# An adaLN block with a selective scan and routed experts: one region per expert, 71 tiles, weights carried in the rows, and another form of the last segment's input

## What was changed

- The early six segments and the last two had a table of tokens of their own, each with up to seven tiles of padding: 55 + 23 = 78 tiles. Now all have one region per expert. A first table lists 41 tiles that the early segments have filled whole; a second one, made once all tokens are routed, lists the other 30: what is left of the early tokens, then the rest. 71 tiles in all.
- The routing weight is written into a column of the token's row. The evicted result is multiplied by it, so the combine only adds: two transposes into the same place in PSUM, straight from the loaded results.
- Six of the eight combines run among the last tiles (four before), and two after them.
- The clears of the table are spread over the eight segments, eight pieces in each.
- The scatters of rows go one at a time, in gaps 9, 12, ..., 30, instead of in pairs in gaps 9, 14, 20 and 26.
- The transpose of delta's first half moves from gap 22 to 24, and VectorE's product with it from gap 24 to 25.
- In the last segment, ScalarE scales the identity by B (128 columns) instead of `duT` (256 columns), GpSimd has no share of it, and TensorE multiplies `duT` with that diagonal matrix instead of transposing.

```diff
-SHARED_TILES, LAST_TILES = tiles_for(SHARED), tiles_for(1)
-TILES = SHARED_TILES + LAST_TILES
-MIX_STEP = SHARED_TILES + 6
+FULL_TILES = EARLY * SEQ * TOPK // P - SPARE_TILES
+OLD_TILES = EARLY * SEQ * TOPK // P + SPARE_TILES
+TILES = NTOK * TOPK // P + SPARE_TILES
+MIX_STEPS = (64, 65, 67, 68, 70, 71)
...
 def pool_chunks(k):
     s = k // NSTATE
-    return 1 + k % 2 if s < 2 else k % 2 if s == SEGS - 1 else 1
+    return 1 + k % 2 if s < 2 else int(s < SEGS - 1)
...
+                    for e in range(2):
+                        clear(s, 2 * ((group_ - 2) % per_seg) + e)
...
             for t in range(TILES):
-                if t == SHARED_TILES:
-                    sp.wait_ge(group[1], GROUP_STEPS)
+                if t == FULL_TILES:
+                    sp.wait_ge(group[1], GROUP_STEPS[1])
...
                 load(t)
-                if t == SHARED_TILES + 8:
-                    results_given(SHARED_TILES)
+                if t == MIX_STEPS[0] - 1:
+                    results_given(OLD_TILES)
                     sp.wait_ge(summed, STEPS * HALVES)
-                    for h in range(GATH_SLOTS // CS):
-                        load_results(h)
-                if t in (SHARED_TILES + 16, SHARED_TILES + 20):
-                    load_results((t - SHARED_TILES) // CS)
+                if t + 1 in MIX_STEPS:
+                    load_results(MIX_STEPS.index(t + 1))
             results_given(TILES)
-            for h in range(SHARED_SEGS, SEGS):
+            for h in range(len(MIX_STEPS), SEGS):
                 load_results(h)
...
-                if f is not None and gap in (9, 14, 20, 26):
+                if f is not None and 9 <= gap and gap % 3 == 0:
                     if gap == 9:
                         scatter_ready(f)
-                    for j in range(TOPK):
-                        scatter(f, (9, 14, 20, 26).index(gap), j)
+                    scatter(f, (gap - 9) // 3 // TOPK, (gap - 9) // 3 % TOPK)
...
-                if gap in (22, 26):
-                    a = (gap - 22) // 4
+                if gap in (24, 26):
+                    a = (gap - 24) // 2
                     turns(f"dT{a}", "FB", f + 1, delta[:, f % 2, a, :])
...
+                    if s < SEGS - 1:
+                        last = turn(db(k, a)[:, c * P:(c + 1) * P], S[:, k % S_SLOTS, c, a * P:(a + 1) * P])
+                    else:
+                        last = product(db(k, a)[:, c * P:(c + 1) * P], duT[:, s % 2, c, a * P:(a + 1) * P],
+                                       S[:, k % S_SLOTS, c, 0:P])
...
-                    for c in range(CH // SEG):
-                        last = turn(PM[:, c * P:(c + 1) * P], mix[:, h % SEG * (CH // SEG) + c, :])
+                for c in range(CS):
+                    for j in range(TOPK):
+                        last = turn(PMX(h)[:, c * P:(c + 1) * P], gath[:, at * CS + c, j, :], start=j == 0)
...
+                        nc.scalar.activation(S[:, k % S_SLOTS, c, 0:P], ident[:, :], ACT.Identity,
+                                             scale=BT[:, s % 2, c, n:n + 1]).then_inc(scaled_act, 1)
...
-                if gap in (24, 27):
-                    a = (gap - 24) // 3
+                if gap in (25, 27):
+                    a = (gap - 25) // 2
                     dve.wait_ge(filled[f"dT{a}"], f + 1)
...
+                V.tensor_copy(row_weight[:, at:at + 1], xs[:, slot, HID + 1:HID + 2]).then_inc(places_read, 1)
...
-                    V.tensor_copy(ob[:, slot, :], PO(par)).then_inc(o_read, 1)
+                    V.tensor_scalar(ob[:, slot, :], PO(par), row_weight[:, at:at + 1], None, ALU.mult).then_inc(o_read, 1)
...
-                    V.tensor_tensor(mix[:, c, :], gath[:, m % GATH_SLOTS, 0, :], wsel[:, b, 0, c:c + 1].to_broadcast([P, HID]),
-                                    ALU.mult).then_inc(mixed, 1)
-                    V.scalar_tensor_tensor(mix[:, c, :], gath[:, m % GATH_SLOTS, 1, :], wsel[:, b, 1, c:c + 1],
-                                           mix[:, c, :], ALU.mult, ALU.add).then_inc(mixed, 1)
```

More of the change, by code:

```diff
@@ L74, in adaln_kernel @@
     c_rows = nc.dram_tensor("c_rows", (SEGS * NSTATE, BANK), fp32, kind="Internal").ap()
-    token_rows = [nc.dram_tensor(f"token_rows{k}", (n, ROW), fp32, kind="Internal").ap()
-                  for k, n in enumerate(EXPERTS * region + SPARE_TILES * P for _, _, region, _ in GROUPS)]
+    token_rows = nc.dram_tensor("token_rows", (EXPERTS * REGION + SPARE_TILES * P, ROW), fp32, kind="Internal").ap()
     results = nc.dram_tensor("results", (TOPK * NTOK + TILES * P, HID), fp32, kind="Internal").ap()
@@ L246, in adaln_kernel @@
                              "y_out", "x1_ready"))
[L247 to L250, removed]
+        route, prob_exp, chosen_ready, places_ready, place = (
+            sem(n) for n in ("route", "prob_exp", "chosen_ready", "places_ready", "place"))
+        cleared = [sem(f"cleared{f}") for f in range(SEGS)]
+        group = [sem(f"group{g}") for g in range(2)]
         written = [sem(f"written{g}") for g in range(SEG)]
@@ L265, in adaln_kernel @@
         SETUP = 15
[L266 to L271, removed]
+        TABLE_GAP = 9
+        TABLE_STEPS = ((0, 1, 5, 7, 11, 12, 13, 14, 15, 16, 17, 18), (0, 1, 3, 6, 10, 11, 12, 14, 16, 17, 18, 19))
+        GROUP_STEPS = tuple(steps[-1] for steps in TABLE_STEPS)
+        MOD_STEPS = 26
         CONSTS = 9
@@ L290, in places, with tile_schedule @@
             return tuple(f if 0 <= f < SEGS else None for f in (front, inner_, tail_))
-        SHARED_SEGS = SHARED * SEG
+        EARLY_SEGS = EARLY * SEG
         def routed(window):
             return window - 2 if 0 <= window - 2 < SEGS else None
[L298 to L304, removed]
+        def tile_schedule(eng, tile, beside, combine, late_):
+            for t in range(TILES + 2 + late_):
                 if t < TAIL_TILES:
@@ L307, in tile_schedule @@
                     beside(2 * t + 1)
[L308 to L312, removed]
+                rnd = min(t // XS_SLOTS, (TILES - 1) // XS_SLOTS)
+                tile(t, t - rnd * XS_SLOTS, rnd)
+                if t - late_ in MIX_STEPS:
+                    combine(MIX_STEPS.index(t - late_))
+            for h in range(len(MIX_STEPS), BATCH * SEG):
+                combine(h)
         @block.sync
@@ L355, in _, with clear @@
             load_rows(1)
[L356 to L364, removed]
+            def clear(f, e):
+                first, n = e * REGION + f * BANK, CS
+                if e == EXPERTS:
+                    first, n = EXPERTS * REGION, SPARE_TILES
+                sp.dma_start(token_rows[first:first + n * P, :].rearrange("(k p) h -> p k h", p=P),
+                             zeros[:, :].unsqueeze(1).to_broadcast([P, n, ROW])).then_inc(cleared[f], 16)
             sp.wait_ge(zeroed, 2)
             per_seg = NSTATE // C_GROUP
-            early = SHARED_CLEARS - 2 * per_seg * 3
-            for i in range(early):
-                clear(i)
             for s in range(SEGS):
@@ L377, in _ @@
                                      ).then_inc(loaded["gateup"], 16)
-                if s == 3:
-                    for i in range(SHARED_CLEARS, CLEARS):
-                        clear(i)
                 if s == SEGS - 1:
+                    clear(s, EXPERTS)
                     sp.wait_ge(delta_ready, SEGS * HALVES)
@@ L562, in _ @@
             for t in range(TILES):
-                for f, first, step in ((SHARED_SEGS, 1, 2), (SHARED_SEGS + 1, 19, 4)):
+                for f, first, step in ((EARLY_SEGS, 1, 2), (EARLY_SEGS + 1, 19, 2)):
                     i, rest = divmod(t - first, step)
@@ L719, in turn_in @@
                 wait(pe, scanned, HALVES * k + a - DBU_BANKS + 1)
+                s = k // NSTATE
                 for c in range(CS):
-                    last = turn(db(k, a)[:, c * P:(c + 1) * P], S[:, k % S_SLOTS, c, a * P:(a + 1) * P])
+                    if s < SEGS - 1:
[3 more added lines that the diff above has]
+                                       S[:, k % S_SLOTS, c, 0:P])
                 last.then_inc(turned_in, 1)
@@ L806, in _ @@
             pe.wait_ge(loaded["gateup"], 32)
-            pe.wait_ge(group[0], GROUP_STEPS)
+            pe.wait_ge(group[0], GROUP_STEPS[0])
             def gate_up(k, par):
@@ L831, in down, with combine @@
                 last.then_inc(o_filled, 1)
[L833 to L837, removed]
+            def combine(h):
+                at = h % (GATH_SLOTS // CS)
+                pe.wait_ge(results_loaded[at], 16 * TOPK * (h // (GATH_SLOTS // CS) + 1))
+                if h == BATCH * SEG - 1:
+                    pe.wait_ge(xt_read, TILES)
+                else:
                     wait(pe, mt_read, h)
-                    pe.wait_ge(mixed, (h + 1) * (CH // SEG * TOPK))
-                    for c in range(CH // SEG):
-                        last = turn(PM[:, c * P:(c + 1) * P], mix[:, h % SEG * (CH // SEG) + c, :])
-                    last.then_inc(mt_filled, 1)
```

(111 more changed lines are left out.)

145 lines of the change are left out of this document (72 added, 73 removed).

## What the kernel has to compute

```python
# x: (4, 1024, 128); per batch six modulation vectors sa, ca, ga, sb, cb, gb
h = layernorm(x) * (1 + ca) + sa
gate = sigmoid(h @ W2 + b2)                     # 256 channels
u = sigmoid(causal_depthwise_conv(h @ W1 + b1))
xp = u @ x_proj_w                               # dt (64), B (16), C (16)
delta = softplus(xp_dt @ dt_proj_w + dt_proj_b)
state[n] = exp(delta * A[n]) * state[n] + delta * B[n] * u    # over 1024 tokens, n < 16
y = sum_n(state[n] * C[n]) + u * D
x = x + ga * ((y * gate) @ Wo + bo)
h = layernorm(x) * (1 + cb) + sb
top2 of softmax(h @ router.T) over 8 experts    # weights w
y = sum over the two: w * (silu(h @ gate_e) * (h @ up_e)) @ down_e   # 352 inner
x = x + gb * y
```

## The kernel as it stood

| | before |
|---|---|
| median of three runs | 788.18 us (785.13 to 788.3) |
| profiled execution, its own time | 783.46 us |
| its span in the profile | 781.7 us |
| TensorE (PE) busy | 647.4 us (83%) |
| VectorE (DVE) busy | 567.5 us (73%) |
| ScalarE (ACT) busy | 552.3 us (71%) |
| GpSimd (POOL) busy | 551.7 us (71%) |
| granted TensorE clock, mean | 0.939 of full speed |
| expert tiles | 78 |

### Its profile

One profiled execution on the slowest core, in us unless ns is written; L12 is line 12 of the kernel. 1 busy time (PEld: TensorE's weight loads), 2 busy tenths in 40 slices (PEclk: granted clock), 3 DMA queues, 4 the chain that ended last, 5 costly groups with the idle time before them and its releaser, 6 DMA issues.

```text
span 781.7 us, 14888 instructions
## 1 busy us (share of the span) xinstructions
PE 647.4 (83%) x4536; PEld 542.7 (69%) x4536; DVE 567.5 (73%) x1181; ACT 552.3 (71%) x1030; POOL 551.7 (71%) x534
## 2 busy tenths in 40 slices
PE   3868879969879987987987996668678999999991
PEld 3334757857657766775775775667667999999991
DVE  5065678888797978968879797889755565555775
ACT  3167978978996986987899598687626655666540
POOL 2055978987889888989988889988925555544440
PEclk9989989989999999999999899989889999999995
DMA  6050665976811971112211121143011222224533
GB/s 211 2 165 2 161 178 165 218 204 153 278 61 69 264 210 66 74 62 76 110 61 62 69 110 70 62 135 119 15 30 54 61 75 75 75 72 130 143 99 128
DMA packets 76205, 85.50 MB, mean 109 GB/s; under 512 B 6848, under 2 KB 67072, under 8 KB 72032
## 3 DMA queue, kind: packets, MB, share of 16 engines
q1 hardware_dynamic: 70432, 72.87, 32.5%
q0 software_dynamic: 4544, 9.58, 3.6%
q10 hardware_dynamic: 1152, 2.10, 0.7%
HBM read 52.68 MB, written 31.84 MB: 108 GB/s over the span
## 4 chain that ended last, share of the span: by engine, by line
PE 42%; POOL 20%; DVE 12%; ACT 12%; issue 10%; DMA 2%; SPq 1%; ACTq 0%; POOLq 0%; DVEq 0%
PE psum L581 27%; PE psum L585 15%; POOL ring L556 13%; DVE ring L1278 4%; ACT S L980 3%; ACT dA L988 3%; POOL S L536 3%; POOL token_rows L467 3%; DVE xn L1062 1%; DVE psum L1091 1%; DVE delta L1097 1%; SPq L415 1%; PE psum L740 1%; POOL state L552 1%; ACT L921 1%
## 5 line engine op out<-in xcount | busy, mean ns | idle before, releaser
L556 POOL TENSOR_TENSOR ring<-ring,Cb 128x1024 f32<-128x1024 f32 x128 | 302.6, 2365 | 28.0 <-DVE ring L1278 22.8
L585 PEld LDWEIGHTS psum<-ident,S 128*128 128x128 f32 x1024 | 126.8, 148 | 121.8 <-issue 82.2
L585 PE MATMUL psum<-ident,S 128*128 128x128 f32 x1024 | 166.0, 288 | 52.4 <-POOL S L536 17.7
L980 ACT ACTIVATE S<-duT,BT 128x256 f32<-128x256 f32 x376 | 163.4, 501 | 54.2 <-PE psum L585 28.9
L988 ACT ACTIVATE dA<-delta,A 128x512 f32<-128x512 f32 x256 | 178.4, 715 | 6.4 <-DVE ring L1278 6.3
L585 PE MATMUL psum<-ident,ring 128*128 128x128 f32 x1056 | 162.1, 284 | 15.3 <-DVE ring L1421 13.4
L1278 DVE TENSOR_TENSOR_SCAN ring<-dA,state,psum 128x512 f32<-128x512 f32 x128 | 159.0, 1268 | 18.6 <-PE psum L585 18.2
L1278 DVE TENSOR_TENSOR_SCAN ring<-dA,psum 128x512 f32<-128x512 f32 x128 | 151.3, 1208 | 23.1 <-PE psum L585 15.0
L585 PEld LDWEIGHTS psum<-ident,ring 128*128 128x128 f32 x1056 | 130.6, 148 | 16.9 <-issue 14.5
L573 POOL DMA_INDIRECT results<-xn,result_at x78 | 75.4, 967 | 93.0 <-DVE xn L1401 84.7
L581 PE MATMUL psum<-uT,S 128*128 128x128 f32 x936 | 119.4, 278 | 0.5 <-issue 0.5
(11 more groups left out here) (203 smaller groups left out, 776.9 us busy)
## 6 DMA issues: line engine op xcount, KB each, us to landing
Cb<-c_rows SPq DMA_DIRECT2D x32, 1024.0 KB, 5.0
token_rows<-zeros SPq DMA_DIRECT2D x34, 544.0 KB, 9.2
uT<-token_rows SPq DMA_DIRECT2D x78, 68.0 KB
ring<-results SPq DMA_DIRECT2D x16, 256.0 KB, 3.4
xT<-in_xT SPq DMA_DIRECT2D x4, 512.0 KB, 5.2
out_T<-xT ACTq DMA_DIRECT2D x8, 256.0 KB, 2.1
stage<-in_xT SPq DMA_DIRECT2D x6, 256.0 KB, 6.6
gateup_w<-in_gate SPq DMA_DIRECT2D x1, 1408.0 KB, 8.4
```

Of the source, the lines that this page charges most:

```text
L556: nc.gpsimd.tensor_tensor(ring[:, k % RING], ring[:, k % RING], Cb[:, group_ % 2, own, :].unsqueeze(1).to_broadcast([P, HALVES, BANK]), AL ...
L585: return nc.tensor.matmul(out, block_in, ident[at, at], is_transpose=True, start=start, stop=True, skip_group_check=True)
L980: nc.scalar.activation(S[:, k % S_SLOTS, c, :], duT[:, s % 2, c, :], ACT.Identity, scale=BT[:, s % 2, c, n:n + 1]).then_inc(scaled_act, 1)
```

## Timing with the edit

Faster: a run takes 5.5% less time than it did.

The kernel after the change took 744.02 us (median of nine runs, 740.59 to 744.58), beside 786.42 us before (ten runs). The ratio is 0.9449, with a 95% interval of 0.9429 to 0.9469: 42 us less. The forecast was 766 us with a range of 755 to 776, so the direction was right and the gain about twice what was said.

What follows compares the result with a forecast made beforehand. TensorE was taken to bound the expert tiles, one per 2.12 us. Tile stage −15, delta stall −5, single scatters −1 and last segment −1 summed to −22 us: 766 us predicted, range 755 to 776.

Steps and rivals of the forecast that it cites:

- 15 us into the tiles and the end: Tile stage: fewer tiles, dearer combines, a shorter end and spread result loads together give −15 us.
- Seven tiles fewer: Expert tiles: 71 instead of 78 take away seven periods of 2.12 us, 14.8 us, all on the path.
- The combines among the tiles: Among the tiles: six combines of eight transposes instead of four of four, 32 transposes more, +3.5 us.
- The end: After the last result lands: some 5.5 us instead of 8.4, −3 us; spreading the burst of eight result loads, −1 us.
- The stall on delta: Scan stage: most of TensorE's 18.0 us wait goes, part of the slack is elsewhere: −5 us over all segments.
- Single scatters: Scan stage: scatters issued singly smooth GpSimd, −1 us.
- The last segment: Last scan segment: ScalarE and GpSimd lose work, TensorE gets 128 records more; taken as −1 us, uncertain.
- the fear: Last segment: the 128 extra records, exposed, cost 36 us and undo the tile stage's gain, 809 us; slower overall: 0.02.
- the estimate of 14 to 20 us: Last segment: TensorE time for 128 more records at 0.11 to 0.16 us each.
- The 16.8 us in which it wasn't busy: Last segment: TensorE's time not busy, set against the 14 to 20 us of extra records.
- The case that had them exposed at a low clock: Last segment, strongest way to the other side: 128 records at about 0.28 us cost 36 us, 809 us; slower overall: 0.02.

## Looking back

### Why the prediction was right in direction and half the size

The main cause of the measured 42 us is the scan stage (from the first scan to the end of the last): it took 471.7 us instead of 502.6, 30.9 us less. Three parts of the change carry it: put back singly, the turns of delta cost 14.8 us, the scatters in pairs 10.8 us and the old input of the last segment 4.4 us; with all three put back together the scan stage took 503.0 us. The forecast had put 7 us there and 15 us into the tiles and the end. The steps of its sum:

- **Seven tiles fewer, 14.8 us of the path: right.** A tile still takes 2.12 us. The combines among the tiles cost 3.0 us more (said: 3.5): before, 54 tiles from the 24th on took 116.9 us, 2.4 us over 54 × 2.12; after, 47 took 105.0 us, 5.4 us over. The first 23 tiles, beside which the last routing runs, took 0.9 us longer. That makes up the 10.9 us by which the time from the first tile's product to the last one's fell.
- **The end, −3 us because fewer combines are left and −1 us because the loads of results are spread: the first was right in kind and too small, the second did not come.** The time from the landing of the last results to the end of the last addition fell from 8.4 to 2.8 us, not to 5.5, because only one group of eight transposes is left after the last landing and not two. The time from the last tile's product to that landing was 11.3 us before and 11.7 us after. So the end is 5.2 us shorter. Tiles and end together gave −16.1 us, where −15 was said.
- **The stall on delta, −5 us: this is the first step that failed, by its size.** TensorE waited 18.0 us for delta in the six segments from 130 to 515 us, and the forecast took most of that for slack that other waits would take up. With delta's turns alone put back the scan stage took 14.8 us more, and the waits came back with 10.7 us from 130 to 500 us; with them alone moved in the old kernel the scan stage took 11.9 us less and the whole kernel went from 785.56 to 770.12 us. The code says why there is a stall: the transpose of delta's first half, in gap 22, waits for both halves, and VectorE makes the second in gaps 22 and 23. So TensorE stands there until VectorE has come past it, and behind that transpose in its queue stand the transposes of `S` for the next steps. VectorE's scans waited 17.4 us for those transposes between 130 and 500 us with the old turns, and 1.0 us between 130 and 515 us with the new. The Trainium skill, "TensorE: Matmul & The Clock Gate", Part 2, says that matmuls stay in program order. The trace agrees with that, by the same 17.4 and 1.0 us.
- **Single scatters, −1 us: the second step that failed, by as much (9.8 us).** With pairs put back the scan stage took 10.8 us more. The forecast had read the scatters as a little smoothing of GpSimd. But what a pair does is visible at another engine: two scatters of about 1 us and the gap between them delay GpSimd's share of `S` by over 2 us, and TensorE then waited for it 12.3 us in all, up to 3.5 us at a time; with single ones it waited 3.2 us, at most 1.3 us. The kernel before had that wait too, with 12.8 us from 130 to 515 us, and the forecast left it out. Whether it is the pairing or the gaps in which the scatters stand was not tried apart.
- **The last segment, −1 us: too small, and the fear was unfounded.** It gave 4.4 us in the segment, 58.5 us with its old input put back against 54.1 us, and 4 us in the median (748.34 against 744.02 us). In the last 54 us of the scan stage TensorE was busy for 52.07 us instead of 40.95, 11.1 us more, below the estimate of 14 to 20 us. The 16.8 us in which it wasn't busy were read from 520 to 580 us, a stretch that reaches 11 us past the last scan; within the last 54 us of the scans it was 13 us. The extra records went into that idle time: the granted clock was 1.00 in that stretch, and VectorE was busy for 51.68 us of the 54. The case that had them exposed at a low clock, for 36 us, did not occur. Its 0.28 us for a record is also a quarter of a group of four (1.10 us); in the longer groups at half speed ten records took 2.00 us.
- **Missed: the handover, from the last scan to the first tile's product, +8.4 us.** It was no term of the sum. The last scatter of the early tokens moved from gap 26 to gap 30 and was issued behind the last multiplication of 2.3 us; its landing (2.33 us) and the load of the first rows (1.96 us) became part of the path, with the issues between them 5.7 us. Another 2.1 us are that GpSimd ends 5.2 us after the last scan and not 3.1 us. With the scatters in pairs in that segment alone the handover fell from 18.7 to 14.1 us and the kernel took 740.45 us, which is not clear of the noise beside 744.02 us. Some 3 us more do not hang on the scatter: with turns, scatters and last input all put back the handover still took 13.5 us against 10.3, and the old kernel with nothing but the turns of delta moved took 13.7 us there. What goes with them is the granted clock of TensorE, 0.52 from 572 to 582 us in the kernel with the three parts back and 0.73 before, at the same work in the same place: for 4 us its groups of records took about twice as long. Why the clock fell earlier was not tried and stays open.

Was it the clock in the scan stage as well? The granted clock there was 0.94 on average before and 0.98 after, at 472 instead of 503 us. Half speed held for some 65 us before and 21 us after, by the profile's record of the clock; with the old turns of delta it was 51 us, with pairs of scatters 24 us. The pairs cost 10.8 us with hardly any of it, and TensorE was busy for only 0.8 us more, so the clock isn't what they act by. For the turns of delta the stall and the clock that fell with it were not separated. With the old turns TensorE ran nearly the same records as after, but was busy for 10.1 us more (426.96 against 416.85 us) and idle for only 4.9 us more. Moved alone in the old kernel, the new turns made it busy for 5.5 us less and idle for 6.5 us less, with half speed falling from 65 to 51 us. So the move of the turns is what gives the time, by both runs; how much of it comes by the shorter stall and how much by the faster records is open.

### What to carry to other kernels

When all engines are 80 to 90% busy and each runs its queue in order, a wait in the middle of a queue need not be covered by slack elsewhere. Over the whole scan stage, the old turns of delta brought 14.3 us of waits back and cost 14.8 us, and the pairs of scatters brought 9.1 us (12.3 against 3.2) and cost 10.8 us. In the old kernel, where other waits stood beside it, a row of 21.6 us taken away alone gave 11.9 us, and TensorE's wait for ScalarE's `S` grew from 11.8 to 21.9 us. So price the rows of waits of the engine that feeds the bottleneck at half to all of what they say, where the forecast took about a quarter, and count every such row and not only the longest. Look also at what a piece of side work delays at other engines, and follow the last piece to its reader: what smooths the middle of a loop can end up behind its last step, in front of everything that waits for it. The numbers are those of one kernel.

### What the runs showed of the hardware that was not expected

Four windows of whole scan stages (length, busy us of each engine, granted clock, DMA share, GB/s): before, after, with delta's turns back, with pairs of scatters back.

```profile
66.00:569.00 503.00, 420.23 (x2816) 339.20 (x2814) 418.24 (x606) 417.22 (x820) 438.28 (x397) 0.94 0.41 119
```

```profile
65.00:537.00 472.00, 416.85 (x2942) 339.51 (x2940) 417.03 (x611) 413.27 (x827) 432.24 (x387) 0.98 0.47 125
```

```profile
64.00:551.00 487.00, 426.96 (x2944) 348.45 (x2943) 419.19 (x611) 412.97 (x828) 432.70 (x387) 0.95 0.45 121
```

```profile
65.00:547.00 482.00, 417.69 (x2938) 340.99 (x2938) 417.04 (x609) 412.91 (x826) 431.18 (x387) 0.98 0.45 123
```

TensorE had about 126 records more after the change and was yet busy for 3 us less (416.85 against 420.23 us); it ran more of them at full clock, with 21 us at half speed instead of 65. With delta's turns put back, nearly the same records took 426.96 us, with 51 us at half speed. A group of nine transposes took 0.98 us at a granted clock of 1.00 and 2.18 us at half speed. An accurate term for added TensorE work has to take the clock of the kernel that results: the fuller queue of the last segment went at 1.00, where the emptier one had 0.90, and 0.91 when only its old input was put back.
